# A key projection one head pair later, and three tiles in other memory, in a two-layer gated cross-attention kernel

## The chip, the cores and the metric

The kernel runs on one core of a Trainium2 chip. The metric is the device time of one execution in microseconds (us), taken as the median of several runs.

## The reference, cut to what matters

The program is two blocks of gated cross-attention and feed-forward on x (8 batches of 100 tokens, width 512), with a context of 8 batches of 722 tokens:

```python
x = x + tanh(g_xattn[0]) * L0_xattn(layernorm(x), ctx, ctx, mask, Wq, Wk, Wv)
x = x + tanh(g_ffn[0])   * L0_ffn(layernorm(x), ...)      # ternary weights, width 2048
x = x + tanh(g_xattn[1]) * L1_xattn(layernorm(x), ctx, ctx, Wq, Wk, Wv, Wo, bo)
x = x + tanh(g_ffn[1])   * L1_ffn(layernorm(x), w_gate, w_up, w_down)
```

Each attention has 16 heads of 32: softmax(q k^T / sqrt(32)) v per batch and head. The second one ends in an output projection (`@ Wo.T + bo`), and what follows it quantizes activations and weights.

## The kernel before, in words

**The work and its order.** The program is written out by hand, engine by engine, with semaphores. Attention L (L is 0 or 1) goes through 64 pairs of heads, i = 0 to 63; pair i belongs to batch i // 8, and a batch has four key groups g of four heads, so that the pairs 8b + 2g and 8b + 2g + 1 use group g. In turn i TensorE does, in this order: `scores(i + 1)` (lines 794 to 799), `turn(i)` (the exponentials turned around, L810), the projections of `beside(i)`, in attention 1 one tile of the output projection where `OUT_AT` names it (`project`, L933, from turn 58), and `weigh(i - 1)` (weights times values, L832; L825 for the last batch of attention 0). The scores of a pair stand in one place in PSUM: VectorE takes the maxima (`peak`, L1208), ScalarE the exponentials (`weights`, L1706), and only then can the next scores be written.

**Projections beside the pairs.** Keys and values of batch b + 1 are projected while batch b is attended to, after the table `BESIDE`. A key job ("k", b, g, half) is 12 matmuls (L751); ScalarE writes its high part (`high_job`, L1675), VectorE its low part (`low_job`, L1196), and SyncE stores both to memory as `kd` (`store_k`, L650). When both halves of a group are stored, and the scores of the pairs before have freed the place, SyncE loads the group back, spread out, into `KS` (`load_k`, L665). The scores of pairs 62 and 63 need group 3 of batch 7. In the last batch only pair 56 has jobs: a value job and the last key job ("k", 7, 3, 1).

**SyncE's queue** is in order, and a wait holds up all that stands behind it. In turn i it issues `load_k`, then the `store_k` of the turn's key jobs, and then the turn's special loads. Turn 57 has such loads: in attention 0 the first four weight units of the feed-forward (`fetch`, L616), in attention 1 seven tiles of x (`xr`, L587). Turn 58 begins with `load_k` of group 3 of batch 7, and in attention 1 goes on to the down weights (`wb`, L596), which wait until that group has landed.

**GpSimd and ScalarE around the change.** In attention 1 ScalarE writes the high part of the output weights (`high_wo`, four instructions at L1745, in turn 56), GpSimd the low part (`low_wo`, L2065). ScalarE and GpSimd then make the high and low parts of each tile of the attention's output (`high_out`, L1757; `low_out`, L2070), which `project` reads. In attention 0 GpSimd splits weight units (`prepare`, L2160 and L2162) and spreads sums (`spread_sums`, L2061), for which TensorE's `turn_sums` (L841) waits. Tiles lie at fixed addresses, so that the waits also guard memory that is used again.

Of the kernel before, what the change touches and what calls it, by code (L numbers as in the profile page):

```python
# [6 lines left out]
F32R = mybir.dt.float32r  # L7
BF16 = mybir.dt.bfloat16
# [7 lines left out]
B, S, D, T, H, W = 8, 100, 512, 722, 16, 32  # L16
# [28 lines left out]
class Chain:  # L45
# [9 lines left out]
    def settle(self):  # L55
# [8 lines left out]
BESIDE = [(("v", 0, 5), ("k", 0, 3, 1)),  # L64
          (("v", 1, 0),),
          (("v", 1, 1), ("k", 1, 0, 0)),
          (("v", 1, 2), ("k", 1, 1, 0)),
          (("k", 1, 0, 1), ("k", 1, 2, 0)),
          (("k", 1, 3, 0), ("k", 1, 1, 1)),
          (("v", 1, 3),),  # L70
          (("v", 1, 4), ("k", 1, 2, 1))]


def beside(i):

    if i >= NP:
        return []
    return [(j[0], i // 8 + j[1]) + j[2:] for j in BESIDE[i % 8] if i // 8 + j[1] < B]


def scaled_at(i):
# [71 lines left out]
NJOB = len(JOBS)  # L153
# [72 lines left out]
def flamingo_kernel(nc, t, out):  # L226
    top = ExitStack()
    with top:
# [76 lines left out]
        def at(name, place, shape, dt=F32):  # L305
            return nc.alloc_sbuf_tensor_at(name, shape, dt, offset=base + place)
# [9 lines left out]
        for L in range(2):  # L316
# [48 lines left out]
        tmp = at("tmp", 92160, [128, B, D])  # L365
        qst = [sg[:, 512 * i:512 * i + 512].bitcast(BF16) for i in range(2)]

        wb0 = at("wb0", 0, [128, 9, 2048], BF16)
        wb9 = at("wb9", 106496, [128, 2, 2048], BF16)
        wb11 = at("wb11", 199008, [128, 2048], BF16)  # L370
        oT = [[at(f"ot{c}{z}", ((203104, 204960), (36864, 114688))[z][i], [128, 4, 115], F32R) for i, c in enumerate("hl")]
              for z in range(2)]
        wo = [at(f"wo{c}", 51200 + 8192 * i, [128, 4, D], F32R) for i, c in enumerate("hl")]
        xr = at("xr", 92160, [128, TILES, D])
        wos = at("wos", 174656, [128, 4, D])
        bo = at("bo1", 183296, [128, D])
# [16 lines left out]

        def down_block(i):

            if i < 9:
                return wb0[:, i, :]
            return wb9[:, i - 9, :] if i < 11 else wb11[:, :]

        def turn_bank(item):  # L400
# [7 lines left out]
        def kd_done(L, m):  # L408
            return 32 * (8 * L + m // 4 + 1)
# [1223 lines left out]
        def _(e):  # L1633
            w = Waits(e)
# [8 lines left out]
            def attention(L):  # L1643
# [97 lines left out]
                def high_wo(k):  # L1741

                    w.wait_ge(d_out, 32)
                    w.wait_ge(p_job, 2 * NJOB)
                    e.activation(wo[0][:, k, :], wos[:, k, :], ACT.Copy).then_inc(a_wo, 1)  # L1745

                def high_out(n):

                    r = ROWS[n]
                    w.wait_ge(a_fin, 4 * (B - 1 + (ROW0[n] + r - 1) // S + 1))  # L1750
                    w.wait_ge(p_job, 2 * NJOB)
                    w.wait_ge(p_pv, NP + 56)
                    for h in range(2):
                        w.wait_ge(d_kd[h][3], kd_done(L, 4 * B - 1))
                    if n >= 2:
                        w.wait_ge(p_out, n - 1)
                    e.activation(oT[n % 2][0][:, :, 0:r], m.QT[:, :, ROW0[n]:ROW0[n] + r], ACT.Copy).then_inc(a_oh, 1)  # L1757
# [92 lines left out]
                for i in range(NP + 1):  # L1850
# [30 lines left out]
                        add_bias(scaled_at(i))  # L1881
                    if L == 0 and 60 <= i < 63:
                        measure_low(i - 60)
                    if L and i == 56:
                        for k in range(4):
                            high_wo(k)
                    if L and i + 1 in OUT_AT:
                        high_out(OUT_AT[i + 1])
                    if L and i == 62:
# [135 lines left out]
        def _(e):  # L2025
# [15 lines left out]
            def attention(L):  # L2041
# [21 lines left out]
                def low_wo(k):  # L2063
                    w.wait_ge(a_wo, k + 1)
                    e.tensor_tensor(wo[1][:, k, :], wos[:, k, :], raw32(wo[0][:, k, :]), ALU.subtract).then_inc(g_wo, 1)  # L2065
# [144 lines left out]
                for i in range(NP):  # L2210
# [21 lines left out]
                    if L and i == 54:  # L2232
                        w.wait_ge(d_out, 32)
                        w.wait_ge(a_g, 1)
                        me.then(e.tensor_scalar(bo[:, :], bo[:, :], G["x1"], None, ALU.mult))
                    if L and i == 56:
                        for k in range(4):
                            low_wo(k)
                    if L and i == 59:
                        tile_roots(0)  # L2240
                    if L and i == 60:
# [100 lines left out]
```

## Time and profile before

| what | value |
|---|---|
| time, median of 3 runs | 1601.22 us (1600.49 to 1602.29) |
| the profiled execution's own time | 1600.63 us |
| its span | 1598.8 us |
| TensorE busy | 1571.7 us, 98% |
| VectorE busy | 1027.6 us, 64% |
| ScalarE busy | 969.8 us, 61% |
| GpSimd busy | 392.7 us, 25% |
| granted TensorE clock, mean | 0.999 |
| chain that ended last, by engine | TensorE 91%, VectorE 3%, ScalarE 2%, DMA 1% |

TensorE is the bound on average. What the shares do not tell is the few places where it stands still; the chain that ended last and the timelines show those. Times in the rows below are us from the start of the span. Attention 0 ends near 496 us, and attention 1 has its last pairs from 1458 us on.

### The profile page before, as it was taken

How to read it: one execution, taken by the hardware profiler on the slowest of the kernel's cores; microseconds unless marked ns; L12 is line 12 of the kernel's file. 1: busy time of each engine (PE TensorE's matmuls, PEld its weight loads, DVE VectorE, ACT ScalarE, POOL GpSimd, SP SyncE). 2: the span in 40 equal slices, each digit the busy share in tenths (PEclk: the TensorE clock that was granted, in tenths of full speed). 3: DMA queues.
4: the chain of work that ended last, by engine and by line, in shares of the span. 5: the costliest groups of instructions: out<-in, count | busy, mean ns of one | idle time of the engine just before them, and what ended most of it. 6: DMA issues, size and time to landing. Idle time of an engine off the chain costs nothing.

```text
span 1598.8 us, 25753 instructions
## 1 busy us (share of the span) xinstructions
PE 1571.7 (98%) x9358; PEld 1433.2 (90%) x9358; DVE 1027.6 (64%) x1824; ACT 969.8 (61%) x2010; POOL 392.7 (25%) x536
## 2 busy tenths in 40 slices
PE   7999999999999999999999999999999999999998
PEld 6899899999988999999999998889989989998765
DVE  7477877787785562223544425637777777778987
ACT  4566677677665455444544435447667677767676
POOL 3121221212134222222222222311102111113651
PEclk9999999999999999999999999999999999999999
DMA  8666767676582225554265643566676667748500
GB/s 245 159 168 168 195 169 190 165 193 177 137 215 83 97 89 185 172 194 163 101 224 195 222 156 97 178 172 180 151 197 161 166 173 181 180 124 207 184 13 30
DMA packets 146803, 257.99 MB, mean 161 GB/s; under 512 B 40859, under 2 KB 91163, under 8 KB 146538
## 3 DMA queue, kind: packets, MB, share of 16 engines
q1 hardware_dynamic: 146506, 256.10, 56.8%
q8 instruction: 86, 1.41, 0.4%
q14 instruction: 51, 0.42, 0.1%
q10 hardware_dynamic: 160, 0.07, 0.0%
HBM read 187.70 MB, written 58.57 MB: 154 GB/s over the span
## 4 chain that ended last, share of the span: by engine, by line
PE 91%; DVE 3%; ACT 2%; DMA 1%; issue 1%; SPq 1%; DVEq 0%
PE ps L1070 32%; PE ps L755 17%; PE ps L751 16%; PE ps L832 8%; PE ps L810 8%; PE ps L893 2%; PE ps L1012 2%; PE ps L799 2%; PE ps L794 2%; PE ps L1025 1%; DMA KS<-kd 1%; PE ps L797 1%; PE ps L798 1%; ACT P L1706 1%; DVE hb L1505 0%
## 5 line engine op out<-in xcount | busy, mean ns | idle before, releaser
L1070 PE MATMUL ps<-ah_f,wh_f 128*128 128x400 f32 (+1 forms) x1296 | 443.8, 343 | 0.9 <-issue 0.9
L1070 PE MATMUL ps<-al_f,wh_f 128*128 128x400 f32 (+1 forms) x1296 | 442.8, 343 | 0.0
L2049 POOL TENSOR_TENSOR cxl<-raw,cxh 128x384 fp32r<-128x384 f32 (+1 forms) x112 | 105.7, 965 | 616.7 <-ACT cxh L1664 616.7
L1592 DVE TENSOR_TENSOR wl_f<-raw_f,wh_f 128x1024 fp32r<-128x1024 f32 x85 | 103.9, 1224 | 234.8 <-POOL wh_f L2039 234.8
L1070 PEld LDWEIGHTS ps<-ah_f,wh_f 128*128 128x128 f32 x1296 | 243.6, 188 | 2.5 <-issue 1.6
L1070 PEld LDWEIGHTS ps<-al_f,wh_f 128*128 128x128 f32 x1296 | 244.2, 188 | 0.0
L1208 DVE TENSOR_REDUCE nmax<-ps 100x1 f32<-100x722 f32 x256 | 220.7, 904 | 33.0 <-PE ps L798 29.5
L1706 ACT ACTIVATE P<-ps,nmax 100x722 f32<-100x722 f32 x256 | 219.9, 861 | 30.8 <-DVE nmax L1208 30.6
L1718 ACT ACTIVATE PT<-ps 128x400 fp32r<-128x400 f32 x384 | 165.9, 505 | 71.7 <-PE ps L810 70.5
L1974 ACT ACTIVATE raw_f<-wl_f 128x1024 f32<-128x1024 f32 x88 | 93.4, 1061 | 175.1 <-DVE wl_f L1592 175.0
L1214 DVE TENSOR_TENSOR PT<-ps,PT 128x400 fp32r<-128x400 f32 x384 | 196.5, 567 | 3.8 <-ACT PT L1718 0.6
L751 PE MATMUL ps<-cxh,wkh 128*128 128x338 f32 (+1 forms) x512 | 173.9, 340 | 8.1 <-DVE cxl L1186 6.3
L2039 POOL CAST wh_f<-raw_f 128x1024 fp32r<-128x1024 f32 x85 | 92.6, 1089 | 340.1 <-PE ps L1070 332.3
L751 PE MATMUL ps<-cxh,wkl 128*128 128x338 f32 (+1 forms) x512 | 169.5, 331 | 0.0
L751 PE MATMUL ps<-cxl,wkh 128*128 128x338 f32 (+1 forms) x512 | 168.8, 330 | 0.0
L755 PE MATMUL ps<-wvh,cxh 128*128 128x512 f32 (+1 forms) x384 | 159.1, 414 | 0.0
L810 PE MATMUL ps<-ident,P 100*128 100x100 f32 (+1 forms) x1536 | 152.9, 249 | 0.7 <-DVE PT L1214 0.7
L810 PEld LDWEIGHTS ps<-ident,P 100*128 100x128 f32 (+1 forms) x1536 | 143.1, 137 | 11.1 <-ACT P L1706 0.9
L832 PE MATMUL ps<-PT,V 128*128 128x400 f32 x720 | 150.9, 345 | 0.4 <-DVE QT L1233 0.4
L755 PE MATMUL ps<-wvh,cxl 128*128 128x512 f32 (+1 forms) x384 | 151.3, 394 | 0.0
L755 PE MATMUL ps<-wvl,cxh 128*128 128x512 f32 (+1 forms) x384 | 150.8, 393 | 0.0
L1196 DVE SCALAR_TENSOR_TENSOR ksl<-ps,cols,ksh 128x384 fp32r<-128x384 f32 (+1 forms) x120 | 71.0, 592 | 110.8 <-ACT ksh L1675 110.8
(210 smaller groups left out, 2587.9 us busy)
## 6 DMA issues: line engine op xcount, KB each, us to landing
KS<-kd SPq DMA_DIRECT2D x192, 361.0 KB
raw_f<-in_h SPq DMA_DIRECT2D x64, 512.0 KB, 4.4
raw_f<-in_gud SPq DMA_DIRECT2D x48, 512.0 KB, 4.6
raw<-in_ctx SPq DMA_DIRECT2D x64, 192.0 KB, 3.9
raw_f<-in_w SPq DMA_DIRECT2D x24, 512.0 KB, 3.7
kd<-ksh SPq DMA_DIRECT2D x60, 192.0 KB, 2.1
kd<-ksl SPq DMA_DIRECT2D x60, 192.0 KB, 2.3
raw<-in_ctx SPq DMA_DIRECT2D x64, 169.0 KB, 4.2
```

The source lines that it names most:

```text
L751: ins = e.matmul(o, m.wk[x][:, k, 128 * j[2]:128 * j[2] + 128], m.cx[y][:, k, off:off + n], start=(k == 0 and c == 0), stop=(k == 3 and c ...
L755: ins = e.matmul(o, m.cx[y][:, k, 128 * kt:128 * kt + KM[kt]], m.wv[x][:, k, :], start=(k == 0 and c == 0), stop=(k == 3 and c == 2))
L810: ins = e.transpose(ps[0:KM[kt], bank, o:o + S], m.P[0:S, (2 * i + h) % 3, 128 * kt:128 * kt + KM[kt]], ident[0:S, 0:S])
L832: ins = e.matmul(o, m.V[b % 2][0:r, kt, g, 128 * pr:128 * pr + 128], m.PT[0:r, i % 2, :, kt, :], start=(kt == 0), stop=(kt == KT - 1))
L1070: return e.matmul(o, p, q, start=start, stop=stop)
L1208: e.tensor_reduce(m.nmax[0:S, c:c + 1], scores_of(n), AX.X, ALU.max, negate=True).then_inc(v_max, 1)
L1214: e.tensor_tensor(lo, ps[:, bank, 0:400].rearrange("p (k n) -> p k n", k=2), raw32(hi), ALU.subtract).then_inc(v_t, 1)
L1592: e.tensor_tensor(wl[:, z, :], raw[:, r, :], raw32(wh[:, z, :]), ALU.subtract).then_inc(v_ul, 1)
L1706: e.activation(m.P[0:S, n % 3, :], scores_of(n), ACT.Exp, bias=m.nmax[0:S, c:c + 1], accum_out=m.rs[0:S, r:r + 1]).then_inc(a_exp, 1)
L1718: e.activation(m.PT[:, i % 2, 0, 2 * x:2 * x + 2, :], ps[:, bank, 0:400].rearrange("p (k n) -> p k n", k=2), ACT.Copy).then_inc(a_t, 1)
L1974: e.activation(raw[:, r, :], raw32(wl[:, z, :]), ACT.Abs, accum_out=low[:, z, 0:1]).then_inc(a_raw, 1)
L2049: e.tensor_tensor(m.cx[1][:, k, off:off + n], m.raw[:, k, off:off + n], raw32(m.cx[0][:, k, off:off + n]), ALU.subtract).then_inc(g_cx, 1)
```

## The change

The last key job goes from turn 56 to turn 57 in both attentions. Since the key weights and the context are then needed one turn longer, the output weights `wo`, the turned outputs `oT` and the down weights `wb0` are put elsewhere; `wo` now lies where the value weights were. Two of the four pieces of `wo` are written in turn 56, as soon as all jobs but one are done, and two in turn 57. `high_out` no longer waits until the last keys are stored, since `oT` no longer lies where they are kept.

```diff
     if i >= NP:
         return []
-    return [(j[0], i // 8 + j[1]) + j[2:] for j in BESIDE[i % 8] if i // 8 + j[1] < B]
+    if i // 8 == B - 1:
+        return [(j[0], B - 1) + j[2:] for j in BESIDE[0][i % 8:i % 8 + 1]]
+    return [(j[0], i // 8 + j[1]) + j[2:] for j in BESIDE[i % 8]]
...
-        wb0 = at("wb0", 0, [128, 9, 2048], BF16)
+        wb0 = at("wb0", 0, [128, 5, 2048], BF16)
+        wb5 = at("wb5", 51200, [128, 4, 2048], BF16)
...
-        oT = [[at(f"ot{c}{z}", ((203104, 204960), (36864, 114688))[z][i], [128, 4, 115], F32R) for i, c in enumerate("hl")]
+        oT = [[at(f"ot{c}{z}", ((114688, 20480), (116736, 118592))[z][i], [128, 4, 115], F32R) for i, c in enumerate("hl")]
               for z in range(2)]
-        wo = [at(f"wo{c}", 51200 + 8192 * i, [128, 4, D], F32R) for i, c in enumerate("hl")]
+        wo = [at(f"wo{c}", 23104 + 8192 * i, [128, 4, D], F32R) for i, c in enumerate("hl")]
...
+            if i < 5:
+                return wb0[:, i, :]
             if i < 9:
-                return wb0[:, i, :]
+                return wb5[:, i - 5, :]
...
                     w.wait_ge(d_out, 32)
-                    w.wait_ge(p_job, 2 * NJOB)
+                    w.wait_ge(p_job, 2 * NJOB - 1)
...
-                    for h in range(2):
-                        w.wait_ge(d_kd[h][3], kd_done(L, 4 * B - 1))
...
-                    if L and i == 56:
-                        for k in range(4):
-                            high_wo(k)
+                    if L and i in (56, 57):
+                        for k in range(2):
+                            high_wo(2 * (i - 56) + k)
...
-                    if L and i == 56:
-                        for k in range(4):
-                            low_wo(k)
+                    if L and i in (56, 57):
+                        for k in range(2):
+                            low_wo(2 * (i - 56) + k)
```

The change adds lines above most of the program, so that an instruction at L751 before stands at L756 after, and so on.

TensorE in attention 1, from the end of turn 56 to `weigh` of turn 57, before (PT and V: weights and values; KS and QS: keys and queries; P: the exponentials):

```order
L832 MATMUL ps<-PT_88,V_1_84 128x400 x6
L794 MATMUL ps<-KS_90,QS_87 100x512
L797 MATMUL ps<-KS_90,QS_87 100x210
L798 MATMUL ps<-KS_90,QS_87 100x210
L799 MATMUL ps<-KS_90,QS_87 100x512
L810 MATMUL ps<-ident,P_77 128x100 x10
L810 MATMUL ps<-ident,P_77 82x100 x2
L832 MATMUL ps<-PT_88,V_1_85 128x400 x6
```

The same stretch of TensorE in the change, where the first three of the job's 12 matmuls are shown:

```order
L837 MATMUL ps<-PT_88,V_1_84 128x400 x6
L799 MATMUL ps<-KS_90,QS_87 100x512
L802 MATMUL ps<-KS_90,QS_87 100x210
L803 MATMUL ps<-KS_90,QS_87 100x210
L804 MATMUL ps<-KS_90,QS_87 100x512
L815 MATMUL ps<-ident,P_77 128x100 x10
L815 MATMUL ps<-ident,P_77 82x100 x2
L756 MATMUL ps<-cxh_73,wkh_82 128x338
L756 MATMUL ps<-cxl_74,wkh_82 128x338
L756 MATMUL ps<-cxh_73,wkl_83 128x338
```

The job stood ahead of the first row; it now stands behind the turned exponentials of pair 57, and `weigh(56)` comes after it.

ScalarE in attention 1, turns 56 and 57, before (V: high part of the value job; ksh: of the key job; woh, oth: high parts of `wo` and `oT`):

```order
L1688 ACTIVATE V_1_85<-ps 82x4x2x64
L1706 ACTIVATE P_77,rs_80<-ps,nmax_81 100x722
L1675 ACTIVATE ksh_95<-ps,cols 128x338
L1745 ACTIVATE woh<-wos 128x512 x4
L1733 ACTIVATE sum_89<-ps 64x200
L1718 ACTIVATE PT_88<-ps 128x2x200 x3
L1706 ACTIVATE P_77,rs_80<-ps,nmax_81 100x722 x2
L1757 ACTIVATE oth_112<-QT_92 128x460
```

The same turns of ScalarE in the change:

```order
L1711 ACTIVATE P_77,rs_80<-ps,nmax_81 100x722 x2
L1693 ACTIVATE V_1_85<-ps 82x4x2x64
L1750 ACTIVATE woh<-wos 128x512 x2
L1738 ACTIVATE sum_89<-ps 64x200
L1723 ACTIVATE PT_88<-ps 128x2x200 x3
L1711 ACTIVATE P_77,rs_80<-ps,nmax_81 100x722 x2
L1680 ACTIVATE ksh_95<-ps,cols 128x338
L1750 ACTIVATE woh<-wos 128x512 x2
L1760 ACTIVATE oth_113<-QT_92 128x460
```

The high keys and half of the output weights moved behind the two exponentials of pair 58, and both exponentials of pair 57 now come ahead of the value job's high part.

SyncE's queue at the end of attention 1 in the change, with the semaphores that each waits for (kd: the stored keys; xr: tiles of x; wb: down weights):

```order
L655 DMA kd<-ksh_95 128x338 [waits v_job]
L655 DMA kd<-ksl_96 128x338
L592 DMA xr<-xs 115x512 [waits p_pv]
L592 DMA xr<-xs 115x512 x5
L592 DMA xr<-xs 110x512
L670 DMA KS_90<-kd 32x4x722 [waits d_kd13,d_kd03,p_sc]
L670 DMA KS_90<-kd 32x4x722 x2
L601 DMA wb_109<-wqd 128x2048 [waits d_wq0,d_ks1,d_wq1,d_qs1,p_job]
```

Nothing moved here against the order before (L650, L587, L665, L596); v_job counts jobs whose low part VectorE has written, and the last job's is now reached a turn later.

## Rows read from the trace of the kernel before

**Rows 1.** Chain that ended last, attention 1, 1459 to 1492 us: start, duration, engine, tile, line

```profile
1462.53 1.88 PE ps L751 x12
...
1464.43 0.55 ACT ksh L1675
...
1465.01 0.58 DVE ksl L1196
...
1465.60 0.34 SPq L650
...
1466.46 0.36 SPq L587
...
1471.94 1.16 SPq L665
...
1473.71 15.50 DMA KS<-kd
```

**Rows 2.** TensorE's timeline, attention 1: start, busy, engine, line, tiles [idle before <-releaser]

```profile
1466.95 1.34 PE L832 MATMUL ps<-PT,V 128*128 128x400 f32 x6
1469.62 0.48 PE L794 MATMUL ps<-KS,QS 96*100 96x512 f32 x1 [1.32 <-ACT P L1706]
...
1472.14 0.46 PE L933 MATMUL ps<-woh,oth 128*115 128x512 f32 x1
...
1489.26 0.47 PE L794 MATMUL ps<-KS,QS 96*100 96x512 f32 x1 [1.50 <-DMA KS<-kd]
```

**Rows 3.** A stretch, attention 1: us, busy of five engines, then clock, DMA share, GB/s

```profile
1468.00:1472.00 4.00, 2.31 (x18) 1.58 (x16) 3.17 (x8) 3.56 (x10) 3.63 (x4) 1.00 0.31 103
```

**Rows 4.** VectorE's timeline, attention 1

```profile
1465.94 1.73 DVE L1208 TENSOR_REDUCE nmax<-ps 100x1 f32<-100x722 f32 x2 [0.37 <-PE ps L798]
```

**Rows 5.** The page's costliest groups: busy, mean ns of one, after the bar

```profile
L1706 ACT ACTIVATE P<-ps,nmax 100x722 f32<-100x722 f32 x256 | 219.9, 861 | 30.8 <-DVE nmax L1208 30.6
```

**Rows 6.** GpSimd's timeline, attention 1

```profile
1465.57 5.02 POOL L2065 TENSOR_TENSOR wol<-wos,woh 128x512 fp32r<-128x512 f32 x4 [10.70 <-ACT woh L1745]
1470.96 1.08 POOL L2070 TENSOR_TENSOR otl<-QT,oth 128x460 fp32r<-128x460 f32 x1 [0.37 <-ACT oth L1757]
```

**Rows 7.** ScalarE's timeline, attention 1

```profile
1464.87 2.18 ACT L1745 ACTIVATE woh<-wos 128x512 fp32r<-128x512 f32 x4
```

**Rows 8.** TensorE's timeline, attention 0

```profile
464.91 1.88 PE L825 MATMUL ps<-PT,V 128*64 128x200 f32 x18
467.65 0.47 PE L794 MATMUL ps<-KS,QS 98*100 98x512 f32 x1 [0.86 <-ACT P L1706]
...
480.25 0.39 PE L794 MATMUL ps<-KS,QS 98*100 98x512 f32 x1
```

**Rows 9.** SyncE's queue, attention 0: start and duration of issues

```profile
463.02 0.34 SPq L650 DMA_DIRECT2D kd<-ksh  x1
...
463.94 1.84 SPq L616 DMA_DIRECT2D raw_f<-in_w  x4
```

**Rows 10.** GpSimd's timeline, attention 0

```profile
467.75 1.04 POOL L2160 CAST wh_f<-raw_f 128x1024 fp32r<-128x1024 f32 x1 [4.15 <-DMA raw_f<-in_w]
...
472.78 0.61 POOL L2061 COPY rx<-rr 100x512 f32<-100x512 f32 x1
```

**Rows 11.** Stretches, attention 0: columns as in rows 3

```profile
475.00:477.00 2.00, 1.63 (x15) 1.25 (x14) 1.87 (x5) 1.74 (x5) 1.92 (x2) 1.00 1.03 218
477.00:479.00 2.00, 2.00 (x24) 1.92 (x23) 1.84 (x3) 1.26 (x4) 1.92 (x3) 1.00 0.62 188
```

**Rows 12.** ScalarE's timeline, attention 0

```profile
480.61 1.18 ACT L1739 ACTIVATE QT<-QT,cols 128x100 f32<-128x100 f32 x4
481.69 1.05 ACT L1974 ACTIVATE raw_f<-wl_f 128x1024 f32<-128x1024 f32 x1
```

**Rows 13.** Who waited for whom on TensorE, whole program: total, times, longest

```profile
PE ps L751 <- DVE ksl L1196: 1.8, 1, 1.8
```

**Rows 14.** A stretch at the program's start: columns as in rows 3

```profile
19.00:20.00 1.00, 1.00 (x5) 1.00 (x4) 0.97 (x3) 0.82 (x2) 0.00 (x0) 0.50 1.04 373
```

## The prediction

> **What bounds the kernel now.** I read four views, in this order. TensorE is busy for 98% of the span, so moving work about can only win where it stands still, and can lose wherever it makes TensorE stand still. The chain of waits comes next, because it names what ended last in the stretch that the change touches. In attention 1 it runs straight through the job that is moved [rows 1]: the key job's matmuls (from 1462.53, for 1.88 us), the high part on ScalarE, the low part on VectorE until 1465.59, the store on SyncE at 1465.60, the seven loads of `xr` behind it from 1466.46, the load of `KS` from 1471.94, and then 15.50 us until those keys have landed, near 1489.2. TensorE's timeline shows who pays: `scores(62)` starts at 1489.26 after 1.50 us of waiting for `KS` [rows 2]. So the last keys are late already, by 1.50 us, and the path that makes them late begins with the moved job. Third, the stretch between 1468 and 1472 has `xr` alone in flight, and only 0.31 of the DMA engines are busy [rows 3]: five of sixteen. `KS`, issued later on the same queue, has its share on those five behind `xr`, which is how I read the 15.50 us. Fourth, the timelines of attention 0, where the same job feeds a load of `KS` that landed in time: `scores(62)` has no wait at 480.25 [rows 8].
>
> What the change fills are two gaps of the pair after: 1.32 us at `scores(59)` in attention 1 [rows 2], and 0.86 us in attention 0 [rows 8], both waits for the exponentials.
>
> **Attention 1: the store, step by step.** The matmuls are the same 12, so TensorE's busy time stays. Without the job in turn 56, `weigh(55)`, `scores(58)` and `turn(57)` all come 1.88 us earlier [rows 1], and the job ends where `weigh(56)` began before, at 1466.95 [rows 2]. The maxima of pair 58 move from 1465.94 [rows 4] to 1464.06 and end 1.73 later, at 1465.79. ScalarE now takes both exponentials first: two of 0.86 us [rows 5], to 1467.51. Only then comes the high part of the keys, 0.55 us [rows 1], to 1468.06, and the low part, 0.58 [rows 1], to 1468.64; VectorE has its own work on pair 57 in hand at that time, so I take up to 0.25 more. The store can go out at about 1468.8 in place of 1465.60: **3.2 us later**.
>
> Everything that SyncE has behind it keeps its order and moves along: two stores, seven loads of `xr`, three of `KS`, twelve of the down weights. None of them has another wait that comes later: `xr` wants `weigh(55)`, which is now earlier, and `KS` wants `scores(59)`, which is not later. So `KS` lands near 1492.4. TensorE reaches `scores(62)` at 1487.76 before (1489.26 less 1.50, rows 2), so its wait grows from 1.50 to some 4.5 us. The down weights wait for `KS` and move by the same 3.2; so do the two last pairs and the feed-forward behind them, whose first product needs those weights later than `KS` by as much as before.
>
> **Attention 1: the gap.** At `scores(59)` the gap is filled: the exponentials end at 1467.51 and TensorE goes on from `weigh(56)` without a wait. But `project(0)`, 1472.14 before [rows 2], wants all of `wo` and the low part of the first tile. GpSimd took 5.02 us for the four low parts, from 0.70 us after ScalarE began on them, and 1.08 for the tile [rows 6, 7]. Two of the four can now begin only after the keys' high part at 1468.06, so they run from about 1468.7 for 2.5 us, and the tile ends near 1472.3, against 1472.04 before. The tile's low part sets the start of `project(0)` in both orders: what `scores(59)` gains, TensorE loses two instructions later. I count the gap at +0.2 us, not on the sum, since the longer wait at `scores(62)` takes it in. The wait taken out of `high_out` is worth nothing: in the rows TensorE waits there for exponentials, not ScalarE for a store. The new addresses of `wo`, `oT` and `wb0` cost nothing: no instruction changes shape.
>
> **Attention 0.** By the same count the job ends where `weigh(56)` began, at 464.91 [rows 8], and the store, 463.02 before, comes 2.0 to 2.6 us after that (two exponentials and the two parts of the keys, less what overlaps): 466.9 to 467.5, that is 3.9 to 4.5 us later; I take 4.3. The weight units behind it [rows 9] move by the same. GpSimd, idle until the first unit lands at 467.75, then works without a break to `rx` at 472.78 [rows 10], so `rx` comes near 477; TensorE wants it near there, so this costs under 1 us. `KS` landed within the stretch in which the DMA share falls from 1.03 to 0.62 [rows 11]; I take 477.6, and 481.4 after (4.3, less some 0.5 because the units now meet emptier queues). `scores(62)` is then 1.15 us later than 480.25. Against that stands the filled gap of 0.86 us and more, which VectorE and ScalarE can use: the four bias instructions and the measurement on ScalarE, 2.2 us that stood ahead of the next exponentials [rows 12], now run inside the wait. I give 0.7 back for it: **+0.5 us**. Bounds: -1.3, if keys and `rx` come in time and the gap is won whole, and +3, if the keys come with the full 4.3 and nothing is given back.
>
> **The clock.** In the program's first stretch, a wait of 1.8 us [rows 13] stands ahead of matmuls at a granted clock of 0.50, the 1.2 GHz level [rows 14]; the wait of 1.50 us at `scores(62)` has the mean clock of the whole span, 0.999, around it. A wait of 4.5 us lies beyond both. It costs nothing if the clock stays, and up to 1.6 us if some 3 us of matmuls run at half speed. VectorE has more to do per pair there than TensorE, so I take +0.3. The Trainium skill, page "TensorE: Matmul & The Clock Gate", section "Part 1: The HAM clock gate (the "warmup" mystery)", says that an idle array falls to half rate and only sustained work brings it back; held to strictly that would make the sum 1.3 us larger than mine, while the wait of 1.50 us here shows no such fall.
>
> **The sum.** Attention 1 +3.2, the clock +0.3, attention 0 +0.5: +4.0 us. The profiled execution took 1600.63, so it would take 1604.6; the median of the runs, 1601.22, lies 0.6 above that execution, and so I predict 1605.2. About 0.2%, or 3.2 us, is what a measurement of this kernel can tell from no change: slower means over 1604.4, faster under 1598.0.
>
> **The rivals.**
> - *The gaps are won and the keys are not late.* If `KS` lands by what TensorE needs and not by when the store was issued, attention 1 wins its 1.50 us and attention 0 its 1.3: 1598.4. It decides if `KS` lands before 1487.8. For it: attention 0, where the load meets its time. Against: the chain of rows 1, in which no link has slack. The Trainium skill, page "DMA: Bandwidth & Descriptors", section "Bandwidth", gives 6.15 us for a load of 1 MB, about what three loads of 32x4x722 words come to; by that `KS` would land near 1482 even if issued 3.2 us later, and this rival would hold. The 15.50 us of this trace speak against it. Chance 0.08.
> - *The shift is shorter.* The five DMA engines could find less ahead of `xr` than before, and attention 0 could keep part of its gap: +2.0 and -0.5, 1602.7. For it: the load before was issued into queues that still had the previous store in them. Chance 0.18.
> - *The clock falls* after the long wait and TensorE pays in full: 1.6 in place of 0.3, 1606.5. Chance 0.12.
> - *Attention 0 pays in full:* the keys there come 4.3 us later and the four weight units with them, +3 in place of +0.5: 1607.7. Chance 0.07.
>
> **How the numbers follow.** The forecast has the other 0.55, with a range of its own from 1604.0 to 1606.4 (store 2.8 to 3.4 us later, attention 0 between 0 and +1.2). The range of 1602.0 to 1607.2 leaves out the first rival and most of the last one. Slower: 0.46 of the forecast's 0.55 and the two last rivals, 0.65. Faster by over 0.2%: half of the first rival, 0.04, as its time lies close to that line. The same: 0.31.
>
> **What would show it.** In the changed profile, attention 1: the store of the last keys near 1468.8 (plus what attention 0 shifts), `xr` right behind it, no wait at `scores(59)`, `project(0)` no earlier than before, and `scores(62)` with a wait of 4 to 5 us for `KS`. In attention 0: the store and the weight units 4 us later, a first wait at `scores(62)`, and the attention's end within 1 us of before. I am wrong if the wait at `scores(62)` of attention 1 does not grow (the queue is then not what makes the keys late), or if it grows and the last pairs make it up.

## The result, and the profile after

The changed kernel is slower: 1609.05 us median of 6 runs (1606.37 to 1609.87) against 1601.65 (1600.49 to 1602.29), a ratio of 1.0046 [1.0036, 1.0056]. The profiled execution took 1609.87 us, its span is 1608.1 and its mean granted clock 0.994. Line numbers are higher by 5 than in the rows of before, and from `high_out` on (L1757 before) by 3.

TensorE's waits in the profile after (total, times, longest); of before, the first was 1.5 us in one wait [rows 2]:

```profile
PE ps L799 <- DMA KS<-kd: 7.2, 2, 3.6
PE ps L938 <- POOL otl L2073: 2.3, 1, 2.3
PE ps L846 <- POOL rx L2064: 1.1, 1, 1.1
```

TensorE's timeline after, attention 0 and then attention 1; the rows answer to [rows 8] and [rows 2]:

```profile
466.54 0.39 PE L799 MATMUL ps<-KS,QS 98*100 98x512 f32 x1
...
477.85 0.56 PE L846 MATMUL ps<-ident,rx 100*128 100x100 f32 x4 [1.14 <-POOL rx L2064]
483.65 0.75 PE L799 MATMUL ps<-KS,QS 98*100 98x512 f32 x1 [3.58 <-DMA KS<-kd]
...
1476.15 0.74 PE L938 MATMUL ps<-woh,oth 128*115 128x512 f32 x1 [2.33 <-POOL otl L2073]
...
1496.81 0.75 PE L799 MATMUL ps<-KS,QS 96*100 96x512 f32 x1 [3.58 <-DMA KS<-kd]
```

Both gaps at `scores(59)` are filled, as the change means to do: in attention 0 it starts 1.11 us earlier than before, without a wait. But each attention now has a wait of 3.58 us for `KS` at `scores(62)`. Ahead of it another wait takes back what was filled: in attention 0 TensorE waits 1.14 us for `rx`, which GpSimd makes, and in attention 1 `project(0)` waits 2.33 us for otl, the low part of the first turned tile.

SyncE's queue after, the same two places:

```profile
467.43 0.34 SPq L655 DMA_DIRECT2D kd<-ksh  x1
...
468.35 1.84 SPq L621 DMA_DIRECT2D raw_f<-in_w  x4
...
470.63 1.47 SPq L670 DMA_DIRECT2D KS<-kd  x3
...
1472.70 0.34 SPq L655 DMA_DIRECT2D kd<-ksh  x1
...
1473.56 5.22 SPq L592 DMA_DIRECT2D xr<-xs  x7
1478.89 2.67 SPq L670 DMA_DIRECT2D KS<-kd  x3
```

In attention 0 the store went from 463.02 to 467.43 and the four weight fetches from 463.94 to 468.35 [rows 9], both 4.41 us later. The issue of the `KS` load did not move as much. Before, it stood here in the same queue:

```profile
469.56 1.27 SPq L665 DMA_DIRECT2D KS<-kd  x3
```

So it is issued only 1.07 us later, and still its keys come more than 3 us later. That was the first hint that in attention 0 not the issue decides but the data of the fetches, which now enter the same DMA engines 4.41 us later and are still moving.

The clock: windows of TensorE after (us, busy and instructions, granted clock, DMA share, GB/s). The first two rows of attention 1 hold the wait itself.

```profile
482.00:484.00 2.00, 0.35 (x1) 0.65 0.40 139
484.00:486.00 2.00, 2.00 (x11) 0.50 0.02 6
486.00:488.00 2.00, 2.00 (x14) 0.50 0.00 0
...
1494.00:1496.00 2.00, 0.00 (x0) 1.00 0.20 56
1496.00:1498.00 2.00, 1.20 (x4) 0.59 0.09 22
1498.00:1500.00 2.00, 2.00 (x13) 0.50 0.91 328
1500.00:1502.00 2.00, 2.00 (x7) 0.50 1.03 371
```

Behind each of the two long waits TensorE works for some 6 us at 0.50, the 1.2 GHz level.

To see where the time went I measure two stretches of TensorE against the profile of before: attention 0 from `scores(57)` (455.28) to the two matmuls behind the last `turn_sums` (496.34), and attention 1 from `scores(57)` (1457.90) to the last eight matmuls (1593.17). The table has them for every kernel run, beside the medians and the ratio to the kernel before, which ran on the same chip. The ratios differ by less than 0.001 from the quotients of these medians.

| run | median, us | against before | ratio | attention 0 | attention 1 |
|---|---|---|---|---|---|
| changed kernel | 1609.05 | +7.4 | 1.0046 [1.0036, 1.0056] | +4.33 | +5.42 |
| r1_changed_again | 1610.63 | +9.2 | 1.0059 [1.0045, 1.0073] | +4.23 | +3.84 |
| e1_memory_only | 1603.08 | +1.8 | 1.0012 [1.0003, 1.0021] | +0.02 | +2.09 |
| e2_only_first | 1608.08 | +6.8 | 1.0036 [1.0022, 1.0049] | +5.51 | +3.01 |
| e3_only_second | 1606.18 | +4.9 | 1.0031 [1.0019, 1.0042] | 0.00 | +3.68 |
| e4_loads_first | 1603.85 | +2.6 | 1.0012 [1.0003, 1.0021] | +1.04 | +1.75 |
| e5_fetches_held | 1603.73 | +2.4 | 1.0014 [1.0005, 1.0023] | +2.24 | +0.34 |
| e6_keys_first | 1607.68 | +6.3 | 1.0036 [1.0022, 1.0050] | +2.17 | +5.90 |
| e8_before_keys_first | 1601.60 | +0.2 | 1.0001 [0.9992, 1.0010] | +0.45 | +0.34 |
| e7_filler | 1608.65 | +7.3 | 1.0038 [1.0024, 1.0052] | +3.41 | +3.79 |
| e9_xr_spread | 1605.87 | +4.4 | 1.0026 [1.0016, 1.0036] | +3.17 | +0.62 |
| e10_xr_spread_keys | 1605.80 | +4.4 | 1.0024 [1.0015, 1.0034] | +4.74 | -0.88 |
| e11_before_xr_spread | 1600.93 | -0.5 | 0.9997 [0.9988, 1.0006] | +0.02 | -1.05 |
| e12_fetches_early | 1605.82 | +4.4 | 1.0027 [1.0016, 1.0037] | +0.28 | +5.11 |
| e13_early_spread | 1601.30 | -0.1 | 0.9998 [0.9989, 1.0007] | +0.19 | +0.50 |
| e14_early_spread_wo | 1600.27 | -1.2 | 0.9992 [0.9983, 1.0001] | +0.26 | -0.88 |
| e15_wo | 1608.67 | +7.2 | 1.0048 [1.0034, 1.0062] | +4.43 | +5.75 |

Outside these stretches a profile differs from that of before by -0.2 to +1.9 us ahead of attention 0 (the program's first stretch), and by -0.6 to +0.5 between the two. The -0.58 of the changed kernel there is not its own: e1, whose attention 0 is that of before, has -0.56. Repeated, attention 0 of the changed kernel agrees within 0.1 us, attention 1 within 1.6.

### The profile page after: what moved, and what is told of

Read it like the earlier page. It is cut to its first block, busy times and chain, and to the rows that moved or that the text cites. A ratio compares the mean times of both kernels' runs of the same rounds, so it can differ in the third digit from the quotient of the medians.

```text
span 1608.1 us, 25752 instructions
## 1 busy us (share of the span) xinstructions
PE 1576.8 (98%) x9358; PEld 1438.8 (89%) x9358; DVE 1027.0 (64%) x1824; ACT 970.3 (60%) x2010; POOL 392.7 (24%) x536
## 4 chain that ended last, share of the span: by engine, by line
PE 92%; DVE 2%; DMA 2%; SPq 1%; ACT 1%; issue 1%; POOL 0%; DVEq 0%; ACTq 0%
PE ps L1075 32%; PE ps L760 17%; PE ps L756 15%; PE ps L815 8%; PE ps L837 8%; PE ps L898 2%; PE ps L1017 2%; PE ps L799 2%; PE ps L804 2%; DMA KS<-kd 2%; PE ps L1030 1%; PE ps L938 1%; PE ps L803 1%; PE ps L802 1%; DMA QT<-in_wk 0%
## 5 line engine op out<-in xcount | busy, mean ns | idle before, releaser
L756 PE MATMUL ps<-cxh,wkh 128*128 128x338 f32 (+1 forms) x512 | 173.9, 340 | 8.1 <-DVE cxl L1191 5.9
L756 PE MATMUL ps<-cxh,wkl 128*128 128x338 f32 (+1 forms) x512 | 169.5, 331 | 0.0
L756 PE MATMUL ps<-cxl,wkh 128*128 128x338 f32 (+1 forms) x512 | 168.7, 329 | 0.0
```

What stands on the lines that cost most here:

```text
L756: ins = e.matmul(o, m.wk[x][:, k, 128 * j[2]:128 * j[2] + 128], m.cx[y][:, k, off:off + n], start=(k == 0 and c == 0), stop=(k == 3 and c ...
```

## The experiments

The theory: the last keys are late, by the transfers that stand with them in SyncE's queue, and the half clock is a consequence of the long wait. The rivals: the new memory, the split of the weight turning, the clock by itself, the projection's own time.

### Which part of the change

**e1_memory_only**

```diff
-    if i // 8 == B - 1:
-        return [(j[0], B - 1) + j[2:] for j in BESIDE[0][i % 8:i % 8 + 1]]
-    return [(j[0], i // 8 + j[1]) + j[2:] for j in BESIDE[i % 8]]
+    return [(j[0], i // 8 + j[1]) + j[2:] for j in BESIDE[i % 8] if i // 8 + j[1] < B]
```

> The changed kernel, with the last key projection back in turn 56 of both attentions; the other memory and the split of the weight turning on ScalarE and GpSimd stay. Late keys (my theory): as before, 1601.7 (1600.5 to 1602.7), scores(62) of the second attention waits 1.5 us or less for KS, no wait over 1 us on KS in the first. Rival that the memory or the split costs: 1604 or more, with the 2.3 us wait for otl at project(0) still there.

Measured: +1.8, above what I gave my theory. Attention 0 is as before, so the new memory costs nothing there. In attention 1 `project(0)` has a wait that before did not have:

```profile
1473.48 0.46 PE L936 MATMUL ps<-woh,oth 128*115 128x512 f32 x1 [2.48 <-POOL otl L2071]
```

GpSimd now makes the second half of `wo`'s low parts one turn later and the tile's low part behind it. `project(0)` starts 1.61 us later against `scores(57)` than before, and the half clock behind it (0.63 and 0.52 in the 4 us from 1474) adds as much again. This takes in the wait for `KS`, which is gone here, and leaves +2.09. So the split has a price of its own, and about half of it is the clock; in the changed kernel a like wait of 2.33 us cancels the filled gap.

**e2_only_first** and **e3_only_second**: `beside` takes the attention as well, and the move is made in the one or the other.

```diff
-    if i // 8 == B - 1:
+    if i // 8 == B - 1 and L == 0:
```

> The changed kernel, with the projection moved in the first attention alone. Late keys: the first attention ends 4.4 us later, of which 0.6 comes back between the attentions, so +3.8: 1605.4 (1604.5 to 1606.2); the 3.6 us wait for KS stands in the first attention alone. Rival that the first attention's loss is only passed on by slack of the stages behind it: 1602.5 or less.

> The changed kernel, with the projection moved in the second attention alone. Late keys plus the half clock behind the wait: +3.5 to +5.5, 1606.0 (1605.0 to 1607.2), scores(62) of the second attention waits 3.6 us. Rival that the wait of the first attention is what lowers the clock or shifts the phase of the second: +2.1 or less there, 1603.7.

Measured: +6.8, above the range I gave it, and +4.9. Each attention loses by itself: 5.5 us in attention 0 where only that is moved, 3.7 in attention 1, and the other attention's wait for `KS` does not appear. Taken from e1 (+1.8), the moves are worth +5.0 and +3.1; the whole, +9.9, is a little above the +7.4 and +9.2 measured for the changed kernel. My sum had 0.5 for attention 0.

### The order on SyncE

**e4_loads_first**

```diff
+                    if L == 0 and i == 57:
+                        ...
+                            fetch(("unit", u))
+                    if L and i == 57:
+                        ...
+                            e.dma_start(xr[0:ROWS[n], n, :], rows_of(X[1], n)).then_inc(d_xl[n], 16)
                     for j in beside(i):
                         if j[0] == "k":
                             store_k(L, m, *j[1:])
```

> The changed kernel, with the order of turn 57 on SyncE turned round: in the first attention the four fetches, in the second the seven loads of xr stand ahead of the store of the last keys. If the order on SyncE's queue is what makes the second attention's keys late: xr starts some 4 us earlier, KS lands 2 to 4 us earlier, the wait at scores(62) falls to 1.5 us or less and the clock holds; the first attention gains 1 us at most, since its fetches wait for the same projection: in all 1605.5 (1603.5 to 1607). If the time of the projection alone sets the keys, whatever stands in between: 1609, both waits at 3.6 us.

Measured: +2.6, at the lower end of what the first theory gave. In attention 1 the wait for `KS` is gone, as expected. In attention 0 3.3 us came back where I allowed 1 at most: the wait went from 3.58 to 2.83, and the half clock behind it was shorter. SyncE's queue of this run shows what limits it now:

```profile
465.38 1.77 SPq L621 DMA_DIRECT2D raw_f<-in_w  x4
467.74 0.33 SPq L655 DMA_DIRECT2D kd<-ksh  x1
...
474.57 1.27 SPq L670 DMA_DIRECT2D KS<-kd  x3
```

The store is issued at its old place, but the load that waits for it goes out 6.8 us behind it: the store's own data are behind those of the fetches.

**e5_fetches_held**: the kernel before, with the fetches alone held back.

```diff
                         w.wait_ge(g_cx, 56)
+                        w.wait_ge(p_sc, 2 * 59 + 1)
                         for u in range(4):
                             fetch(("unit", u))
```

> The kernel before, projection in turn 56 and the store of the last keys at its old time, but in the first attention the four fetches on SyncE wait for the first scores of turn 59, so they are issued 5 us later (469 in place of 463.9) while the issue of the KS load moves by some 1.3 us only. If what makes the last keys late is the data of the fetches that stand ahead of them: KS lands 4 to 5 us later, scores(62) of the first attention waits some 3.5 to 4.5 us, in all +3 to +4.5 against before: 1605.2 (1604.2 to 1606.2). If the time of the projection and of the store sets it: +0 to +1.3, 1602.5 at most, no wait over 1.5 us.

Measured: +2.4. SyncE's queue and TensorE's timeline of this run:

```profile
463.21 0.34 SPq L651 DMA_DIRECT2D kd<-ksh  x1
...
469.22 1.76 SPq L617 DMA_DIRECT2D raw_f<-in_w  x4
...
471.43 1.36 SPq L666 DMA_DIRECT2D KS<-kd  x3
```

```profile
482.99 0.47 PE L795 MATMUL ps<-KS,QS 98*100 98x512 f32 x1 [2.29 <-DMA KS<-kd]
```

The projection and the store are as before, and the wait is there. Late fetches are enough to make the keys late, though the size (2.29 us) is below the 3.5 I expected. The load itself, behind the fetches in the queue, is issued 1.87 us later here than before, so e5 alone does not part the fetches' data from the issue of the load; e12 below does.

**e6_keys_first** and **e8_before_keys_first**: the same edit on the changed kernel and on the one before.

```diff
-                        for u in range(4):
-                            fetch(("unit", u))
+                        fetch(("unit", 0))
...
                     if L == 0 and i == 58:
+                        for u in range(1, 4):
+                            fetch(("unit", u))
...
-                        for n in range(TILES):
+                        for n in range(3):
...
                     if L and i == 58:
+                        for n in range(3, TILES):
+                            e.dma_start(xr[0:ROWS[n], n, :], rows_of(X[1], n)).then_inc(d_xl[n], 16)
```

> The changed kernel, with the load of the last keys ahead of most bulk transfers on SyncE: in the first attention one fetch stays ahead of it and three go behind it, in the second three loads of xr stay ahead and four go behind. If the bulk in front of the keys is the cause: no wait over 0.5 us for KS in either attention, the clock holds at 1.00 behind turn 61, the 1.2 us that the projection fills at scores(59) are kept in the first attention, and the 1.5 us wait of before in the second is gone too: 1598.5 (1597.5 to 1600.5), faster than before by some 2.5. If the projection one turn later is itself too late for the keys: waits of 2 us or more stay, 1604 or more.

> The kernel before with the same order on SyncE as the run of the changed kernel beside it (one fetch and three loads of xr ahead of the keys, the rest behind). First attention: nothing waited for KS before, so 0. Second: the 1.5 us wait at scores(62) goes: 1599.8 (1599 to 1601.3). If the order itself costs (xr or the fetches too late for GpSimd, which TensorE then waits for): 1602.5 or more.

Measured: +6.3 and +0.2, both misses. No wait for `KS` is left in e6, but others took its place. TensorE's and GpSimd's timelines of e6:

```profile
1485.48 0.74 PE L942 MATMUL ps<-woh,oth 128*115 128x512 f32 x1 [4.40 <-POOL otl L2077]
```

```profile
1478.31 1.29 POOL L2084 TENSOR_TENSOR xr<-xr,bo 115x512 f32<-115x512 f32 x1 [3.13 <-DMA xr<-xs]
1483.03 1.26 POOL L2084 TENSOR_TENSOR xr<-xr,bo 115x512 f32<-115x512 f32 x1 [3.44 <-DMA xr<-xs]
1484.25 1.08 POOL L2077 TENSOR_TENSOR otl<-QT,oth 128x460 fp32r<-128x460 f32 x1
```

The second tile of `xr`, issued ahead of the keys, still came later than in the changed kernel (1483.03 here, 1480.10 there, and attention 1 began 0.88 us earlier here), GpSimd stood on it, and the turned tile that TensorE wants stood behind GpSimd. In attention 0 the load of `x` stood behind three fetches, and VectorE waited 2.90 us for it. In the changed kernel this order wins nothing: what is put behind becomes the next late thing. In e8 the wait for `KS` of attention 1 is gone as well, but the clock fell to 0.50 behind the wait of 1.32 us at `scores(59)`, where it stood at 1.00 in the profile of before, and that lost about as much (a window of e8):

```profile
1472.00:1474.00 2.00, 2.00 (x11) 0.50 0.73 210
```

### The clock

**e7_filler**: TensorE does 14 needless matmuls ahead of its wait for the last keys, in both attentions.

```diff
+                    if i == NP - 2:
+                        w.wait_ge(a_exp, LAST * L + 2 * i - 1)
+                        for _ in range(14):
+                            e.matmul(ps[0:S, 0, :], m.QS[0:R, b % 2, 2 * (i % 8), :], m.KS[0:R, 1 - z, 0, 0:512],
+                                     start=True, stop=True)
                     w.wait_ge(d_ks[z], ks_done(L, i // 2))
```

> The changed kernel plus 14 needless matmuls of 512 columns (0.23 us each, 3.3 us in all) on TensorE ahead of its wait for KS at scores(62), in both attentions, so that it is busy while it would wait; what they write is written over. The clock falls because of the wait, and costs some 1 us in the first and 1.7 us in the second attention: granted clock 1.00 in the stretches behind the keys that showed 0.50, 1606.3 (1605.3 to 1607.3). If the clock falls for another reason, or its fall costs nothing on the path: 1609 (1608 to 1610).

Measured: +7.3, above the range I gave it, but the clock did what I expected. Windows of e7, behind the keys of attention 0 and of attention 1:

```profile
486.00:488.00 2.00, 1.88 (x17) 1.00 0.05 18
488.00:490.00 2.00, 1.59 (x17) 1.00 0.00 0
...
1498.00:1500.00 2.00, 1.35 (x12) 1.00 0.21 31
1500.00:1502.00 2.00, 2.00 (x14) 1.00 0.87 344
```

With TensorE busy through most of the wait the clock stays at 1.00, while in the other runs it falls to 0.50 behind each of the twelve longest waits of these stretches (3.07 to 4.70 us); so the wait is what lowers it. What it costs is best read from the start of `scores(62)` to the end of the stretch, since the keys of attention 0 came 0.8 to 1.0 us later in e7 than in the two profiles of the changed kernel (in e2, without needless matmuls, they came as late). In attention 0 this takes 15.39 us in e7, 17.11 and 17.21 in the changed kernel, 16.09 in the kernel before; in attention 1 103.93, 105.62 and 104.27, and 103.91 before. So the clock costs 1.7 to 1.8 us in the first and 0.3 to 1.7 us in the second.

### The five engines of xr

**r1_changed_again** is the changed kernel as it is. **e9_xr_spread** cuts each tile's load in two, **e11_before_xr_spread** does the same to the kernel before:

```diff
-                            e.dma_start(xr[0:ROWS[n], n, :], rows_of(X[1], n)
-                                        ).then_inc(d_xl[n], 16)
+                            cut = 16 * ((ROWS[n] - 1) // 16)
+                            e.dma_start(xr[0:cut, n, :], rows_of(X[1], n)[0:cut]).then_inc(d_xl[n], 16)
+                            e.dma_start(xr[cut:ROWS[n], n, :], rows_of(X[1], n)[cut:ROWS[n]]).then_inc(d_xl[n], 16)
```

> The changed kernel itself once more, beside the runs that follow on the same chip: +7.4 (+6 to +9) against before, waits of 3.6 us for KS at scores(62) in both attentions. If the wait in either attention differs from run to run by over 1 us, the readings of single profiles have to be taken with that much.

> The changed kernel with each of the seven loads of xr (115 rows, the last 110) cut in two transfers, 112 (96) rows and the rest. If the loads of xr are slow because they keep five of sixteen DMA engines busy (share 0.31 in the rows) and the keys of the second attention wait behind them: DMA share near 1.0 behind their issue, xr and KS landed by 1486 in place of 1496, no wait for KS at scores(62) of the second attention, no half clock there; the first attention is as it is in the changed kernel. So 3.7 us and the 1.7 us of the clock less: +2 to +4 against before, 1604.3. If the store of the last keys or the memory they cross sets it: as the changed kernel, +7.4.

> The kernel before with the loads of xr cut in two in the same way: its 1.5 us wait for KS at scores(62) of the second attention goes, nothing else changes: 1599.9 (1599 to 1601). If GpSimd, which adds the bias to xr, or its otl is what ends last there: 1601.4, no change.

Measured: +9.2 and +4.4, each just above its range, and -0.5, all on one chip. Windows of e9 behind the issue of `xr`:

```profile
1474.00:1478.00 4.00, 2.46 (x6) 0.67 0.95 268
1478.00:1482.00 4.00, 4.00 (x22) 0.90 1.03 239
1482.00:1486.00 4.00, 4.00 (x25) 1.00 0.91 180
```

The DMA share is 0.91 to 1.03 where uncut loads alone held 0.31 [rows 3]. The down weights, which wait for the keys, go out at 1487.67 in place of 1496.88, the wait for `KS` in attention 1 is gone, and that attention ends at +0.62 in place of +5.42 and +3.84. What is left of the loss of attention 1 is less than what the half clock behind the wait for otl costs, as e10 shows. The Trainium skill, page "DMA: Bandwidth & Descriptors", section "Why a DMA increments its semaphore by 16 and not by 1", says that a transfer runs on the largest number of engines up to 16 that divides the slowest dimension of both its sides; 115 rows then make five and 112 make sixteen, and both shares agree with it. In the kernel before, the 1.5 us wait goes too, and its profile's attention 1 ends 1.05 us earlier; the medians cannot tell the -0.5 from no change.

**e10_xr_spread_keys**: as e9, with one fetch ahead of the keys' load in attention 0, three behind it, and `row` and `x` ahead of these three.

> As the run with xr cut in two, and in the first attention one fetch ahead of the keys' load and three behind it and behind the small loads (row and x) that DVE waits for. If the late keys of the first attention come from the fetches alone, and the 3 us that the first such order lost at the end of this attention from x, which stood behind three fetches: no wait for KS in either attention, clock at 1.00, and the gaps filled at scores(59) are kept: -1.5 in the first, about -1 in the second, 1599 (1597.5 to 1601). If another transfer is late instead (the third fetch for ScalarE's measurement, which stands ahead of its softmax): 1603 or more.

Measured: +4.4, a miss. The keys are in time, and so is the load of `x`; now the fetches are late. TensorE's timeline of e10, and GpSimd's:

```profile
497.29 0.93 PE L878 MATMUL ps<-ident,x 100*128 100x100 f32 x4 [3.31 <-DVE x L1336]
```

```profile
485.03 1.04 POOL L2166 CAST wh_f<-raw_f 128x1024 fp32r<-128x1024 f32 x1 [3.62 <-DMA raw_f<-in_w]
...
493.64 0.22 POOL L2126 TENSOR_SCALAR rq<-mv 100x1 f32<-100x1 f32 x1
```

GpSimd stands 3.62 us for the second unit; behind its units stand the roots `rq`, which VectorE wants to normalise `x`, and TensorE wants that. Attention 0 ends at +4.74, as bad as with late keys.

Attention 1 is that of e9, with the same wait for otl (2.34 us there), but here the clock stayed at 1.00 behind it:

```profile
1478.38 0.47 PE L941 MATMUL ps<-woh,oth 128*115 128x512 f32 x1 [2.32 <-POOL otl L2076]
```

```profile
1478.00:1480.00 2.00, 1.62 (x7) 1.00 1.01 290
1480.00:1482.00 2.00, 2.00 (x12) 1.00 0.94 267
```

It ends at -0.88 in place of e9's +0.62. The two do the same there, so a fall of the clock behind this one wait is worth 1.5 us.

### Less in front of the keys, and nothing put behind

The raw units 2 and 3 lie in memory that does not depend on the last key job. **e12_fetches_early** issues them ahead of the store:

```diff
+                    if L == 0 and i == 57:
+                        w.wait_ge(g_cx, 56)
+                        for u in (2, 3):
+                            fetch(("unit", u))
                     for j in beside(i):
...
-                        for u in range(4):
+                        for u in range(2):
                             fetch(("unit", u))
```

> The changed kernel; in the first attention the fetches of units 2 and 3, whose memory does not depend on the last key projection, are issued ahead of the store of the last keys, units 0 and 1 stay behind it. If the fetches' data in front of the keys are the whole cause there: 1 MB less in front of KS, at the 4 fetches' pace of 8 to 9 us some 4 us, so no wait over 0.5 us for KS at scores(62), no half clock, the gap at scores(59) stays filled, the attention ends at -1.5 to 0 against before in place of +4.4; the second attention stays as in the changed kernel: +3 to +5 in all, 1605.3. If not: +6 or more.

Measured: +4.4, within 0.6 us of what I expected. No wait for `KS` is left in attention 0, which ends at +0.28 in place of +4.33. Attention 1 is that of the changed kernel. This settles attention 0: its loss is the data of the fetches in front of the keys. What is left there is a short wait for `rx`, and the clock behind it, by e12's timeline and windows:

```profile
477.54 0.93 PE L850 MATMUL ps<-ident,rx 100*128 100x100 f32 x4 [1.11 <-POOL rx L2068]
```

```profile
476.00:478.00 2.00, 0.89 (x8) 0.85 1.00 221
478.00:480.00 2.00, 2.00 (x14) 0.50 0.54 165
480.00:482.00 2.00, 2.00 (x17) 0.80 0.01 3
```

Here the filled gap goes: `scores(61)` starts 1.8 us earlier than before against `scores(57)`, and `scores(62)` 1.0 later. Of that, 1.11 are the wait for `rx`, which GpSimd makes behind the first unit, and some 1.4 the clock (half of 2 us, and a fifth of 2 us).

**e13_early_spread** is e12 and e9 together. **e14_early_spread_wo** also turns the output weights whole in turn 56 again, and **e15_wo** does that alone:

```diff
-                    if L and i in (56, 57):
-                        for k in range(2):
-                            high_wo(2 * (i - 56) + k)
+                    if L and i == 56:
+                        for k in range(4):
+                            high_wo(k)
```

and the same for `low_wo`.

> As e12, with the loads of xr cut in two as well: both attentions without a wait for KS; -1 in the first, +0.6 in the second as in the run with xr alone: 1601 (1599.5 to 1602.5). If the two hang together in a way I don't see: 1603.5 or more.

> As e13, and the output weights of the second attention turned in turn 56 whole, as before, in place of two and two in turns 56 and 57. If the split makes otl late and so gives the filled gap back: the 2.3 us wait at project(0) goes to 0.5 or less, the second attention ends 1.5 to 2.5 us earlier: 1599 (1597.5 to 1600.5), faster than before. If the work on ScalarE in turn 56 then delays the exponents of turn 57 by as much: 1601, as e13.

> The changed kernel with the output weights turned whole in turn 56, nothing else. The keys still land where they did, so what is gained at project(0) is lost again in the wait for KS at scores(62): the 2.3 us wait for otl goes, the wait for KS grows by as much: the changed kernel's time within 1 us, +7 to +8.5. If the wait for otl is on the path by itself: +5.5 or less.

Measured: -0.1, -1.2 and +7.2. e13 is where the two causes add up: the changed kernel's whole loss is gone, within what can be told. With the split undone, e14 is at 0.9992 [0.9983, 1.0001], the lowest median of all, but not certainly below the kernel before. The new memory is still in place there, so it costs nothing that can be seen. e15 alone gains nothing, as expected; TensorE's timeline of e15:

```profile
1483.89 0.46 PE L938 MATMUL ps<-woh,oth 128*115 128x512 f32 x1 [2.85 <-POOL otl L2073]
...
1498.70 0.75 PE L799 MATMUL ps<-KS,QS 96*100 96x512 f32 x1 [4.70 <-DMA KS<-kd]
```

The wait at `project(0)` goes, and comes back at `project(1)` and at the keys, which land no earlier than they did (1.3 us later against `scores(57)` in this profile). And even in e14 `project` still waits for otl, 0.91 and 1.34 us at two later tiles, so that its attention 1 (-0.88) is no better than that of e11 (-1.05), where nothing was moved, or of e10, which keeps the split: what undoing the split takes away is the long wait behind which the clock can fall, as it did in e13.

## Why the prediction was right or wrong

**The sign and the mechanism of attention 1 were right.** The store was to be 3.2 us later; it is 7.10 later, of which 3.84 were there when attention 1 began: 3.26. `xr` and `KS` follow at once, `project(0)` is 0.17 later (I had +0.2), and the keys land 3.71 us later (3.48 in the repeated run; I had 3.2). That the keys stand behind loads on five engines is shown by e9. The wait at `scores(62)` is 3.58, below the 4.5 forecast, because TensorE comes there 1.63 us later than before against `scores(57)`: 0.17 at `project(0)`, and the rest by the half clock behind the wait for otl.

**The step that failed is the term for attention 0**, +0.5 where the profile has +4.33. Its main part is the keys. I took them to land at 477.6 before and 481.4 after, since the units "now meet emptier queues", and `scores(62)` to be 1.15 us late. They landed at 483.6, and `scores(62)` is 3.31 us late against `scores(57)`. The runs show why: the fetches' data, not the issue of the load, set the time at which the keys land, so the load takes part in the full 4.41 us of the fetches (e12 unmakes it with the job still moved; e5 makes keys late without moving it). The windows of before would have told it. I read the two that end at 479; the next ones were

```profile
478.00:480.00 2.00, 2.00 (x25) 1.00 0.32 113
480.00:482.00 2.00, 1.88 (x18) 1.00 0.01 4
```

so the transfers may have ended only near 479, and there was little slack ahead of 480.25. The Trainium skill, page "DMA: Bandwidth & Descriptors", section "Queues, rings and completion order", says that each DMA engine takes descriptors in the order of its ring; e4 and e5 agree, where store and keys wait behind the fetches' data.

**The 0.7 that I gave back** was right by itself. The bias instructions and the measurement run inside the wait, and where the clock held, `scores(62)` to the end takes 15.39 us (e7) and 15.37 (e12) against 16.09 before. In the changed kernel TensorE comes out of the wait at half clock, which takes this back and 1.0 more (17.11). The gap itself was lost elsewhere: TensorE is 1.76 us ahead at `scores(61)`, and the wait for `rx`, which I had put at under 1 us, takes 1.14 of it before the wait for `KS` takes what is left.

**The clock is the second step that failed**: +0.3 at one place. It falls at both, to 0.50, and also behind the otl wait; behind `scores(62)` it costs 1.7 to 1.8 us in attention 0 and 0.3 to 1.7 in attention 1. In the profile of the changed kernel +4.33 is then 3.31 for the keys, less 0.7, and 1.7 for the clock; +5.42 is 3.71 and 1.7.

**The rivals.** "Attention 0 pays in full" (+3) and "the clock falls" (+1.6 in place of +0.3) both came true. I had priced them as alternatives, with 0.07 and 0.12. Both follow from one cause, late keys, and together they give 3.2 + 1.6 + 3 = 7.8 over 1600.63, with the 0.6 to the median 1609.0; measured, 1609.05. That these meet so closely is luck: the parts of the profiled execution come to 9.75, and it is the slowest of the six. The range ended at 1607.2 because it held no case with both. The rival that the keys are not late fell. The one with the shorter shift was wrong for both attentions.

**The filled gaps** were judged rightly in attention 1: GpSimd's tile takes the gain back (the changed kernel, e9). That the split of `wo` is itself worth +2.1 us where the job is not moved (e1, the clock included), I had not priced.

## What to carry to other kernels

Moving a producer one turn later moves every bulk transfer that waits for it or stands behind it in the queue; ask when the data in front of the critical load will have drained, and not only when that load is issued. When two rivals follow from the same cause, price the case in which both come true. A load whose row count divides badly holds back all that shares its engines; here, cutting 115 rows into 112 and 3 took away most of what attention 1 had lost.

## What the runs showed of the hardware that I had not expected

The granted clock can fall or stay behind one and the same wait of TensorE. Behind the wait of 2.32 to 2.34 us for otl at `project(0)` it fell to 0.50 in the changed kernel, e9 and e13 and stayed at 1.00 in e7, e10 and e12. Behind the wait for `rx` it fell in e12 (1.11 us) and stayed in e14 (1.08 us). Behind 2.83 us (e4, for `KS`) it fell, and behind 2.85 us (e15, for otl) it stayed. A fall behind `project(0)`'s wait is worth 1.4 to 1.5 us (e10 against e13 and e9), as much as the gaps that the change set out to fill, so one profile does not price a wait of this size. The Trainium skill, page "TensorE: Matmul & The Clock Gate", section "Part 1: The HAM clock gate (the "warmup" mystery)", says that an idle array falls to half rate; e7 agrees, where busy work held it at 1.00.

What is issued behind a transfer may delay it too, as one profile has it. In e6 a tile of `xr` issued ahead of the keys was added 3.8 us later, counted from `scores(57)`, than in the changed kernel, although its issue was no later and nothing more stood in front of it; the keys' load behind it was issued earlier.
